# Two LayerNorms ahead of an attention stack: one wait taken away, copies in pairs, buffers zeroed on GpSimd, unread products on TensorE

## What was changed

In the first LayerNorm TensorE waits for `ident` alone; `sel`, used much later, gets a semaphore of its own. The copies out of PSUM take two tiles each, and VectorE makes those of the upper half of `skewed`. The zeroing of the stack's buffers moves from the stack's block (VectorE; GpSimd for `diag` and `band`) to GpSimd in the block of the second LayerNorm. TensorE does five products there, and twelve in slot 0 of the stack, whose results nobody reads.

```diff
 def add_and_normalise(...):
             def _(pe):
                 if iload is not None:
-                    pe.wait_ge(iload, 32)
+                    pe.wait_ge(iload, 16)
                 if add:
                     ...
+                for k in range(warm):
+                    pe.matmul(ps_q[:, 0:2 * P], ident[:, :], yT[:, 0:2 * P], start=True, stop=True, skip_group_check=True)
                 if turn:
                     for k in range(tiles):
                         if picked:
+                            if k == 0:
+                                pe.wait_ge(picked[3], 16)
                             ...
             def _(act):
-                    for k in range(tiles):
-                        after(act, "x_turned", both(k))
+                    for pair in range(tiles // 2):
+                        after(act, "x_turned", 2 * pair + 2)
+                        at = slice(2 * P * pair, 2 * P * pair + 2 * P)
                         if plain is not None:
-                            act.activation(plain[:, tile(k)], bank(ps_x, k), ACT.Copy).then_inc(norm["x_out"], 1)
+                            act.activation(plain[:, at], ps_x[:, pair, 0:2 * P], ACT.Copy).then_inc(norm["x_out"], 1)
                         if skewed is not None:
-                            act.activation(skewed[0:HALF, tile(k)], bank(ps_x, k)[0:HALF, :], ACT.Copy).then_inc(norm["x_out"], 1)
-                            act.activation(skewed[HALF:DIM, P * k + 1:P * k + P + 1], bank(ps_x, k)[HALF:DIM, :],
-                                           ACT.Copy).then_inc(norm["x_out"], 1)
+                            act.activation(skewed[0:HALF, at], ps_x[0:HALF, pair, 0:2 * P], ACT.Copy).then_inc(norm["x_out"], 1)
             def _(dve):
+                    if skewed is not None:
+                        for pair in range(tiles // 2):
+                            after(dve, "x_turned", 2 * pair + 2)
+                            dve.tensor_copy(skewed[HALF:DIM, 2 * P * pair + 1:2 * P * pair + 2 * P + 1],
+                                            ps_x[HALF:DIM, pair, 0:2 * P]).then_inc(norm["x_out"], 1)
 def windowed_attention_stack(..., normalise):
+        def prepare(pool):
+            pool.memset(XS[HALF:DIM, 0:1], 0.0).then_inc(zeroed, 1)
+            pool.memset(x1[HALF:DIM, 0:1], 0.0).then_inc(zeroed, 1)
+            pool.wait_ge(zeroed, 2)
+            pool.memset(kT[:, :, 0:W], 0.0).then_inc(zeroed, 1)
+            pool.memset(eps[:, 0:1], 2.0 ** -62).then_inc(zeroed, 1)
+            pool.memset(eps[:, 1:2], LN_EPS).then_inc(zeroed, 1)
+            pool.memset(diag[:, :, :, :, :, :], 0.0)
+            pool.memset(band[:, :, :, :, :], 0.0).then_inc(band_zeroed, 1)
+
+        normalise(prepare)
             def _(pe):
                     if head:
                         project_v(m, 1)
+                    if m == 0:
+                        for k in range(12):
+                            pe.matmul(ps_s[:, 0, :, :].rearrange("p h k -> p (h k)"), st.ident16[:, :], st.mask16[:, 0, :],
+                                      start=True, stop=True, skip_group_check=True)
             def _(dve):
-                dve.memset(XS[HALF:DIM, 0:1], 0.0).then_inc(zeroed, 1)
-                dve.memset(kT[:, :, 0:W], 0.0).then_inc(zeroed, 1)
-                dve.memset(x1[HALF:DIM, 0:1], 0.0).then_inc(zeroed, 1)
-                dve.memset(eps[:, 0:1], 2.0 ** -62).then_inc(zeroed, 1)
-                dve.memset(eps[:, 1:2], LN_EPS).then_inc(zeroed, 1)
                 dve.wait_ge(zeroed, ZEROED)
             def _(pool):
                 make_tables(0, TILES)
-                pool.memset(diag[:, :, :, :, :, :], 0.0)
-                pool.memset(band[:, :, :, :, :], 0.0).then_inc(band_zeroed, 1)
 def build(nc, a, out):
-                    sp.dma_start(sel[:, :], a["sel"]).then_inc(iload, 16)
+                    sp.dma_start(sel[:, :], a["sel"]).then_inc(sel_loaded, 16)
-            add_and_normalise(nc, norm, before, "_1", ident, X, TILES, yT=YT, skewed=XS)
-            windowed_attention_stack(nc, sems, st, ident, XS, YT)
+            windowed_attention_stack(nc, sems, st, ident, XS, YT, lambda aside: add_and_normalise(
+                nc, norm, before, "_1", ident, X, TILES, yT=YT, skewed=XS, aside=aside, warm=5))
```

More of the change, by code:

```diff
@@ L44, in add_and_normalise @@
 def add_and_normalise(nc, norm, before, tag, ident, X, tiles, loads=None, x_dram=None, yT=None, plain=None, skewed=None,
-                      picked=None, out_dram=None, stored=None, iload=None, aside=None):
+                      picked=None, out_dram=None, stored=None, iload=None, aside=None, warm=0):
     with ExitStack() as ctx:
@@ L180, in add_and_normalise @@
             before[name] += tiles * turn
-        for name, count in (("eps_set", 1), ("y_ln", add), ("y_rstd", add), ("x_ln", turn), ("x_rstd", turn), ("x_out", tiles * outs)):
+        for name, count in (("eps_set", 1), ("y_ln", add), ("y_rstd", add), ("x_ln", turn), ("x_rstd", turn), ("x_out", tiles // 2 * outs)):
             before[name] += count
@@ L363, in load_first, with windowed_attention_stack @@
         self.load_ff(sp, 1)
-def windowed_attention_stack(nc, sems, st, ident, XS, YT):
+def windowed_attention_stack(nc, sems, st, ident, XS, YT, normalise):
     with ExitStack() as ctx:
@@ L409, in windowed_attention_stack @@
         bias = sb("bias", [P, 2, 2 * FF])
+        zeroed, band_zeroed = sem("zeroed"), sem("band_zeroed")
+        ZEROED = 5
+        def prepare(pool):
[8 more added lines that the diff above has]
+        normalise(prepare)
         ps_q, ps_k = ps("ps_q", [P, INNER]), ps("ps_k", [P, INNER])
@@ L419, in windowed_attention_stack @@
         ps_bias = ps_q[:, N:N + 2 * FF]
-        names = ("zeroed", "band_zeroed", "qk_proj", "v_proj", "squared", "ssq_done", "norm_ln", "rn_done", "normed", "cosined", "sined", "rotated", "tables",
+        names = ("qk_proj", "v_proj", "squared", "ssq_done", "norm_ln", "rn_done", "normed", "cosined", "sined", "rotated", "tables",
                  "turned", "q_half_out", "qk_out", "v_out", "scored", "maxed", "shifted", "exped", "summed", "recipd", "scaled",
@@ L425, in windowed_attention_stack @@
                  "down_done", "x_done", "bias_proj", "bias_done")
-        (zeroed, band_zeroed, qk_proj, v_proj, squared, ssq_done, norm_ln, rn_done, normed, cosined, sined, rotated, tables,
+        (qk_proj, v_proj, squared, ssq_done, norm_ln, rn_done, normed, cosined, sined, rotated, tables,
          turned, q_half_out, qk_out, v_out, scored, maxed, shifted, exped, summed, recipd, scaled,
@@ L430, in windowed_attention_stack @@
          down_done, x_done, bias_proj, bias_done) = map(sem, names)
-        ZEROED = 5
         band_moved = [sem(f"band_moved{par}") for par in range(2)]
@@ L1375, in build @@
         ident, sel = sb("ident", [P, P]), sb("sel", [P, QB])
-        iload, stored = (sems.enter_context(nc.semaphore(n)) for n in ("iload", "stored"))
+        iload, sel_loaded, stored = (sems.enter_context(nc.semaphore(n)) for n in ("iload", "sel_loaded", "stored"))
         norm = {n: sems.enter_context(nc.semaphore("ln_" + n)) for n in (
@@ L1392, in build @@
                 nc, norm, before, "_0", ident, X, TILES, loads=first_loads(loads), x_dram=a["x"], plain=XT[:, 1:1 + N], iload=iload))
-            add_and_normalise(nc, norm, before, "_1", ident, X, TILES, yT=YT, skewed=XS)
-            windowed_attention_stack(nc, sems, st, ident, XS, YT)
+            windowed_attention_stack(nc, sems, st, ident, XS, YT, lambda aside: add_and_normalise(
+                nc, norm, before, "_1", ident, X, TILES, yT=YT, skewed=XS, aside=aside, warm=5))
         power_attention(nc, sems, a, XT[:, 1:1 + N], XQ, YQ, lambda loads, aside: add_and_normalise(
-            nc, norm, before, "_2", ident, X, TILES, loads=loads, aside=aside, yT=YT, plain=XT[:, 1:1 + N], picked=(sel, XR, XQ)))
+            nc, norm, before, "_2", ident, X, TILES, loads=loads, aside=aside, yT=YT, plain=XT[:, 1:1 + N], picked=(sel, XR, XQ, sel_loaded)))
         swiglu(nc, sems, a, XQ, YT[:, 0:NQ], lambda loads: add_and_normalise(
```

## The computation

```python
x = x + layernorm(linear_attention(layernorm(x)))    # elu+1 features, 16 heads, short convolution
x = x + layernorm(windowed_stack(layernorm(x)))      # 6 layers, below
x = x + layernorm(power_attention(layernorm(x)))
x = x + layernorm(swiglu(layernorm(x)))              # x: (4, 512, 128) float32

def windowed_stack(x):                               # 16 heads of 64, window 32
    for i in range(6):
        x = attn(shift_tokens(x)) + x                # q, k: normalised, scaled, rotated; softmax over 64 keys
        x = ffn(shift_tokens(x)) + x                 # layernorm, 128 -> 2 x 341, a * gelu(gate), -> 128
    return x
```

## The kernel as it stood

| | us |
|---|---|
| median of 3 runs | 614.83 |
| the runs | 614.83, 616.25, 603.26 |
| profiled execution, its own time | 604.86 |
| its span, slowest core | 603.1 |
| spans of the eight cores | 597.2 to 603.1 |

### Its profile

The page is one execution under the profiler, slowest core; times in us unless marked ns, Lnnn a source line. Parts: engine busy times, 40 slices in busy tenths (PEclk is TensorE's granted clock), DMA queues, the critical chain, the costliest instruction groups (busy, mean ns, idle before and its releaser), DMA issues. The chain is left out here.

```text
span 603.1 us, 15659 instructions; the slowest of 8 cores (597.2 to 603.1 us)
## 1 busy us (share of the span) xinstructions
PE 512.5 (85%) x6228; PEld 356.3 (59%) x6228; DVE 433.0 (72%) x668; ACT 422.3 (70%) x743; POOL 369.0 (61%) x251
## 2 busy tenths in 40 slices
PE   3465779999999999999999999999997663888765
PEld 2223347766777676677767776677776542444433
DVE  2534788888888988888788887888894323577833
ACT  3342478888788888888888887888886641466653
POOL 0047887877688777777877876788672106266400
PEclk9756899999999999999999999999998795555577
DMA  4910001131015211142023400221111103000010
GB/s 105 311 68 0 3 23 29 41 90 53 14 50 138 62 24 32 53 141 48 16 64 78 123 24 18 59 55 20 24 29 25 21 2 98 0 1 2 2 39 9
DMA packets 30456, 30.04 MB, mean 50 GB/s; under 512 B 15408, under 2 KB 24112, under 8 KB 29616
## 3 DMA queue, kind: packets, MB, share of 16 engines
q1 hardware_dynamic: 30384, 29.05, 18.4%
HBM read 20.64 MB, written 0.13 MB: 34 GB/s over the span
## 5 line engine op out<-in xcount | busy, mean ns | idle before, releaser
L946 POOL TENSOR_TENSOR wa_qks<-wa_qkn,wa_tab_s 128x512 f32<-128x512 f32 x96 | 147.8, 1560 | 60.6 <-DVE wa_qkn L812 60.6
L952 POOL TENSOR_TENSOR wa_qkc<-wa_qkc,wa_qks 128x1024 f32<-128x1024 f32 x48 | 113.1, 2357 | 33.0 <-DVE wa_qkc L821 28.8
L806 DVE TENSOR_REDUCE wa_ssq<-wa_sq 128x16 f32<-128x1024 f32 x48 | 58.5, 1219 | 28.8 <-ACT wa_sq L684 28.0
L716 ACT ACTIVATE wa_band<-wa_probT 32x512 f32<-32x512 f32 x96 | 60.2, 627 | 8.1 <-DVE wa_probT L850 5.1
L821 DVE TENSOR_TENSOR wa_qkc<-wa_qkn,wa_tab_c 128x1024 f32<-128x1024 f32 x48 | 64.3, 1340 | 1.5
L525 PE MATMUL wa_ps_q<-st_qkv,XS 128*128 128x512 f32 x96 | 52.6, 674 | 4.6 <-DVE wa_eps L800 3.0
L525 PE MATMUL wa_ps_k<-st_qkv,XS 128*128 128x512 f32 x96 | 47.8, 620 | 8.4 <-ACT wa_kT L703 8.2
L956 POOL TENSOR_TENSOR wa_prob<-wa_prob,wa_srec 128x1024 f32<-128x1024 f32 x24 | 45.7, 1903 | 13.8 <-DVE wa_srec L841 12.9
L583 PE MATMUL wa_ps_vo<-wa_band,wa_v_sb 128*64 128x128 f32 x768 | 53.4, 282 | 0.1
L536 PE MATMUL wa_ps_vo<-st_qkv,XS 128*128 128x512 f32 x96 | 53.5, 640 | 0.0
L601 PE MATMUL wa_ps_t<-wa_o_sb,st_o 128*128 128x128 f32 x384 | 47.7, 278 | 1.4 <-ACT wa_o_sb L722 1.4
(11 more groups left out here) (192 smaller groups left out, 1108.8 us busy)
## 6 DMA issues: line engine op xcount, KB each, us to landing
st_qkv<-in_w_qkv SPq DMA_DIRECT2D x6, 1024.0 KB, 7.0
wa_band<-wa_probT SPq DMA_DIRECT2D x72, 64.0 KB, 2.0
st_qkv<-in_w_qkv SPq DMA_DIRECT2D x6, 512.0 KB, 4.6
st_o<-in_w_o SPq DMA_DIRECT2D x6, 512.0 KB, 5.0
st_up<-in_w_up SPq DMA_DIRECT2D x6, 384.0 KB, 6.7
wa_v_prev<-wa_v_sb SPq DMA_DIRECT2D x72, 32.0 KB, 1.9
st_down<-in_w_down SPq DMA_DIRECT2D x6, 192.0 KB, 6.7
wa_diag<-wa_probT SPq DMA_DIRECT2D x72, 16.0 KB, 1.9
```

Of the source, the lines that this page charges most:

```text
L716: act.activation(band[rows, n % 2, wd], probT[rows, n % 2, 1], ACT.Copy).then_inc(band_own, 1)
L806: dve.tensor_reduce(ssq[:, x, :], sq[:, x], AX.X, ALU.add).then_inc(ssq_done, 1)
L946: last = pool.tensor_tensor(qks[:, x, :, to], qkn[:, x, :, src], table, ALU.mult)
L952: pool.tensor_tensor(qkc[:, x], qkc[:, x], qks[:, x], ALU.add).then_inc(rotated, 1)
```

## Measured

The kernel now needs 0.84% less time.

| | before | after |
|---|---|---|
| median, us | 602.84 (8 runs) | 597.06 (8 runs) |
| fastest, us | 601.52 | 596.40 |
| median of the runs that the ratio compares, us | 602.00 (5 runs) | 596.79 (7 runs) |
| ratio | | 0.9916, 95% interval 0.9898 to 0.9933 |
| spans of the eight cores, profiled execution | 597.2 to 603.1 | 589.8 to 597.7 |

The ratio amounts to about 5 us: faster, by less than 2%.

The account below looks back on a forecast made before the run. The change acts in the first 62 us, a chain of short dependent steps with no engine full, before a serial stack. 2.0 + 2.2 + 0.6 x 1.8 + 0.5 x 2.7 = 6.6 us off 603: 596.5 us, range 590 to 606.

Parts of the forecast that it names:

- its two main terms: First LayerNorm without the wait for sel, 2.0 us; second LayerNorm's end with paired copies and earlier zeroing, 2.2 us.
- the 2.4 put down for it: Clock gains at both q projections through unread products: 0.6 x 1.8 plus 0.5 x 2.7 us.
- The stack passes it on: Stack runs one slot after another, so nearly all of the 6.6 us saved ahead shifts everything after it.
- First LayerNorm, 2.0 us forecast: Transposes no longer wait for sel and follow the scaled tile by about 0.3 us: 1.9 us, paired copies perhaps 0.1.
- End of the second LayerNorm, 2.2 us forecast: Double-width copies on ScalarE and VectorE end near 34.2, zeroing (0.8 us) already done on GpSimd; projection about 2.2 us earlier.
- The fear that zeroing on GpSimd would slow VectorE: Second LayerNorm: zeroing slows VectorE's work there; part of the other side at 606 us, no chance of its own.
- First q projection at the full clock, 0.6 x 1.8 us forecast: Stack's first q projection, 3.75 us before, about 1.8 us less if five unread products hold the clock up; held at 0.6.
- Second q projection and the transposes before it, 0.5 x 2.7 us forecast: Slot 0's twelve unread products keep the clock up: some 1.8 us on the projection, about 0.9 on transposes; held at 0.5.
- the forecast's gap of about 3 us: Time expected between slot 0's twelve products and the transposes, about 3 us; the reason for holding that gain at 0.5.
- The feared other side: Clock falls in both places, twelve products (5 us) delay the transposes, zeroing slows VectorE, later waits take the rest: 606 us.

## Review

### Why the prediction was right, and which of its terms missed

The prediction said: a chain of short steps ahead of the stack gets shorter, the stack passes that on, 596.5 us in a range of 590 to 606, about 6.6 us less. Measured were 597.06 us and a ratio of 0.9916 (0.9898 to 0.9933), about 5 us less. Direction and range held, and so did the mechanism in its two main terms. That the number came within 1 us was partly luck: the clock brought 0.4 us of the 2.4 put down for it and the first LayerNorm 0.5 too little, and 1.4 us that nobody forecast came in the stack and behind it.

- **Main cause: two pieces of waiting on the path ahead of the stack are gone.** The first LayerNorm's transposes waited for a matrix that they don't read, and the second LayerNorm ended in eight serial copies and five fills. The first q projection of the stack starts at 32.81 us instead of 36.20 (mean of the cores), 3.4 earlier. With the first wait put back alone the kernel took 599.1 us, with the copies and fills put back alone 599.8, against 596.8. The time of the slowest core scatters too much to size them; the mean span of the eight cores over the compared executions does it: 594.9 and 595.7, against 593.4, so 1.5 and 2.3 of the 4.8 by which it fell (598.2 before). The unread products add nothing (593.4 without them), and the last microsecond is not accounted for by any run.
- **The stack passes it on: right.** The gain was 3.4 us at its start, 3.7 at slot 1, 4.3 at its end. Single cores scatter more than that last step: the way from slot 1 to the stack's end took 430.0 to 431.4 us on the eight cores.
- **First LayerNorm, 2.0 us forecast: mis-sized, 1.4.** The transposes came 1.46 earlier on average. With the wait put back they came 1.6 later, the first q projection 1.0 and the mean span 1.5. They now begin about 0.5 us behind the start of the first scaled tile, not 0.3, and that tile is ready at times that depend on when the inputs arrive (transposes at 6.62 to 7.62 on the eight cores).
- **End of the second LayerNorm, 2.2 us forecast: right, 2.0.** Copies 1.35 and fills 0.64, each put back alone. The fear that zeroing on GpSimd would slow VectorE fell: its four scalings took 1.36 us beside the fill of 128x4096, 1.37 in the kernel before, its four additions 0.89 in both. The fill itself took 3.53 us, in the stack 3.51.
- **First q projection at the full clock, 0.6 x 1.8 us forecast: failed, nothing.** It took 3.70 us on average (3.68 before). The five products do lift the clock, as these windows of core 4 of the changed kernel show (window, length, busy and matmuls, PEclk, DMA share, GB/s), but they end at 28.3, and the clock falls at 30.6, just before the transposes begin (30.72). All four of those took 0.46 to 0.47 us, as before, where they took 0.33 on core 6, the one core on which the clock was still up:

```profile
26.00:27.00 1.00, 1.00 (x4) 0.50 0.94 287
27.00:28.00 1.00, 1.00 (x6) 0.91 0.98 295
28.00:29.00 1.00, 0.31 (x2) 1.00 0.91 311
29.00:30.00 1.00, 0.00 (x0) 1.00 1.13 364
30.00:30.60 0.60, 0.00 (x0) 1.00 0.85 306
30.60:31.00 0.40, 0.28 (x2) 0.50 0.89 343
31.00:32.00 1.00, 0.97 (x4) 0.50 0.80 296
33.00:34.00 1.00, 1.00 (x2) 0.50 0.12 38
```
  The step that failed is the condition, that five products hold the clock up: the forecast gave no figure for how long they last or for the gap behind them. It was 2.4 us here, and 1.6 on core 6, where they lasted longest (4.30 us) and where the clock fell only behind the transposes, still before the projection.
- **Second q projection and the transposes before it, 0.5 x 2.7 us forecast: mis-sized, about 0.4.** The twelve products took 2.75 us and not the 5 of the lower level, since the clock was up; so the forecast's gap of about 3 us was 4.0 (on core 4 they end at 43.2, the transposes start at 47.2). On seven cores the clock is still up there and falls while the transposes run (on core 6 it had fallen before, and they took 1.94 us). On core 4:

```profile
46.00:47.00 1.00, 0.00 (x0) 1.00 0.00 0
47.00:48.00 1.00, 0.84 (x6) 0.83 0.00 0
48.00:49.00 1.00, 0.65 (x4) 0.50 0.00 0
49.00:53.20 4.20, 3.78 (x5) 0.50 0.00 0
```
  The transposes gain 0.4 us (1.94 to 1.53), the q projection behind them nothing (3.73, before 3.69). Without any unread product slot 1 comes 0.47 us later, and that is all they are worth on the path. The feared other side, that they end behind the rotation and delay the transposes, didn't come; that the clock would fall in both places did, and cost no more than the hoped-for gain.
- **The size that the clock would have had was right up to slot 1, not behind it.** With ten and 29 products instead of five and twelve the first q projection took 1.96 us on seven of eight cores, the second on all, and slot 1 came another 4.3 us earlier. But 3.1 of them were left at the end of the stack, the mean span of the cores over the compared executions fell by 2.7 (593.4 to 590.7), and the kernel's time only to 596.3. Where the rest went is open.
- **What nobody forecast: about 0.9 us behind the stack.** Of it 0.4 lie in the LayerNorm after the stack, which got paired copies (15.45 to 15.01 us up to the power attention's first product, mean of the cores; 14.6 to 15.2 in the six kernels of the experiments, all of which have them). That the pairing is the cause is argued and not shown: no run put these copies back, and the single cores of the changed kernel lie between 14.4 and 17.0. The rest lies in the power attention, whose length changes from core to core with the clock granted in it, and wasn't caused by the change as far as any run shows.

The Trainium skill, "TensorE: Matmul & The Clock Gate", section "What's actually happening", says that the default state is the lower level, that activity releases it, and that what counts is the time of activity and not the number of matmuls. On the last point the traces agree, as far as the number alone didn't decide here: ten equal products lasted 6.17 us on one core and 4.48 us on another, and it was the second whose q projection then ran at the lower level.

### What to carry to other kernels

Look in the timeline for engines released by something they don't read, and for serial copies and fills between two meetings of the engines: in this kernel, whose blocks follow one another, what they cost was kept to the end (2.0 us at the second LayerNorm's end, 2.3 in the mean span). Unread products were worth their place only where they lasted until the real work started: five that ended 2.4 us early and twelve that ended 4.0 us early bought 0.5 us at slot 1 and nothing in the mean span, while ten that ended within 0.3 us of it and 29 that ended 0.8 us before it, on seven of eight cores, bought 4.8 us at slot 1 and 2.7 in the mean span, all against none. Since a fixed number of them ends early on a core whose clock is already up, and the slowest core is the metric, look at all the cores, not at the mean. And read what is gained at the start of a pipeline again at its end.

### What the runs showed of the hardware that was not expected

- The idle time after which the clock fell differed by almost a factor of two. Behind the five products of the changed kernel it fell after 2.2 to 2.4 us of idle time, on seven of the eight cores. Behind the twelve it outlasted 4.0 us of it on core 4 and fell within the transposes that ended it. Behind ten products, on core 0, it fell within four transposes that came after 1.58 us of idle time. So short work after a gap didn't keep it up, and what came next paid for it.
- The power attention, a stretch of short products with waits between, took 66.7 to 71.4 us over the 48 core profiles of six kernels, from its first product to the next LayerNorm, with a mean granted clock of 0.67 at the short end and 0.54 at the long one. Within one execution the cores lay up to 4.3 us apart (66.7 to 71.0, in the kernel with the second LayerNorm's end as before), almost as much as the whole gain, and the metric takes the slowest of eight. For effects of a microsecond the starts of named instructions, averaged over the cores, said more than the times did.
- A fill of 128x4096 on GpSimd and VectorE's float32 work on tiles of 128x128 ran side by side without either getting slower (3.53 to 3.51 us, 1.36 to 1.37).
